# A perceiver block's cross attention: two of 32 bias units summed on GpSimd into the mask, twelve half accumulations per step on TensorE

## The edit

Units 0 and 1 of the 32 leave the chain. GpSimd computes them for the next step, on halves of 1024 columns: a multiply and add, a maximum with zero and multiply by the weight, and an addition into the mask tile, besides the old scaling of the mask, now made by halves too. These 14 operations per step stand behind the splits of slots 4 to 7 and 11 to 14. The chain has 60 half accumulations left: four per slot, but three in slots 0, 4, 8 and 12. TensorE makes the first one of each of the other twelve slots, VectorE makes 48. GpSimd prepares six diagonal matrices instead of four. The mask is loaded in two halves, in slots 2 and 10. For the first steps the prologue sums the two units with twelve operations on GpSimd.

```diff
@@ -16,8 +16,13 @@
 K = 32
 FILT = 512
 NB = T // 128
-UNITS = 2 * K
-BY_TENSOR = tuple(4 * j for j in range(1, NH, 2))
+NPOOL = 2
+PER_HALF = K - NPOOL
+UNITS = 2 * PER_HALF
+PER_SLOT = (3, 4, 4, 4, 3, 4, 4, 4)
+FIRST_OF = tuple(sum((2 * PER_SLOT)[:j]) for j in range(NH + 1))
+assert FIRST_OF[NH] == UNITS and FIRST_OF[NH // 2] == PER_HALF
+BY_TENSOR = tuple(FIRST_OF[j] for j in range(NH) if j % 8 in (1, 2, 3, 5, 6, 7))
 NDIAG = len(BY_TENSOR) // 2
...
-                if j == 8 and kind != LAST:
-
-                    sp.wait_ge(bias_added, at(s, UNITS, K + 1))
+                if j in (2, 10) and kind != LAST:
+
+                    half = j // 8
+                    sp.wait_ge(bias_added, at(s, UNITS, half * PER_HALF + 1))
                     b2 = snap(sp, (s + 2) % B)
-                    sp.dma_start(mask[:, :], mask_dram[bass.ds(b2, 1), :].to_broadcast([128, T])).then_inc(mask_loaded, 16)
+                    cols = slice(half * (T // 2), (half + 1) * (T // 2))
+                    sp.dma_start(mask[:, cols], mask_dram[bass.ds(b2, 1), cols].to_broadcast([128, T // 2])).then_inc(mask_in[half], 16)
...
+        MASK_WORK = {4: (0, (0, 1)), 5: (0, (2, 3)), 6: (0, (4,)), 7: (0, (5, 6)),
+                     11: (1, (0, 1)), 12: (1, (2, 3)), 13: (1, (4,)), 14: (1, (5, 6))}
+
+        def mask_op(kind, s, par, hf, op):
+
+            cols = slice(hf * (T // 2), (hf + 1) * (T // 2))
+            if op == 0:
+                pool.wait_ge(gw_pool_ready, at(s, 1, 1))
+                pool.wait_ge(mask_in[hf], at(s, 16, 16))
+            elif op == 1:
+                pool.wait_ge(side_next, at(s, 16, 16))
+            if kind != FIRST or hf or op:
+                pool.wait_ge(mask_step, at(s, 14, 7 * hf + op))
+            k = (op - 1) // 3
+            here = side[:, par * T + hf * (T // 2):par * T + (hf + 1) * (T // 2)]
+            if op == 0:
+                pool.sem_inc(pool_paced, 1)
+                ins = pool.tensor_scalar(mask[:, cols], mask[:, cols], gw_pool[:, 3 * K:3 * K + 1], Q_UP, ALU.add, ALU.mult)
+            elif op % 3 == 1:
+                pool.sem_inc(pool_paced, 1)
+                ins = pool.tensor_scalar(mask_unit[:, :], here, gw_pool[:, k:k + 1], gw_pool[:, K + k:K + k + 1],
+                                         ALU.mult, ALU.add)
+            elif op % 3 == 2:
+                pool.sem_inc(pool_paced, 1)
+                ins = pool.tensor_scalar(mask_unit[:, :], mask_unit[:, :], 0.0, gw_pool[:, 2 * K + k:2 * K + k + 1],
+                                         ALU.max, ALU.mult)
+            else:
+                ins = pool.tensor_tensor(mask[:, cols], mask[:, cols], mask_unit[:, :], ALU.add)
+            ins.then_inc(mask_step, 1)
...
-                    pool.tensor_copy(gw_pool[:, :], gw_all[:, bass.ds(lay * (4 * K) + 3 * K, 1)]).then_inc(bto_here, 1)
+                    if kind != FIRST:
+                        pool.wait_ge(mask_step, at(s, 14, 0))
+                        pool.sem_inc(pool_paced, 1)
+                    pool.tensor_copy(gw_pool[:, :], gw_all[:, bass.ds(lay * (4 * K), 3 * K + 1)]).then_inc(gw_pool_ready, 1)
                 if j == 0 and kind != LAST:
 
                     if kind != FIRST:
                         pool.wait_ge(bias_added, at(s, UNITS, 0))
                     pool.wait_ge(gw_dve_ready, at(s, 1, 1))
                     for n in range(NDIAG):
-                        k = BY_TENSOR[n]
+                        k = NPOOL + BY_TENSOR[n]
                         ins = pool.tensor_tensor(diag[:, n, :], ident[:, :], gw_dve[:, k:k + 1].to_broadcast([128, 128]), ALU.mult)
                     ins.then_inc(diag_ready, 1)
                 parts_of(kind, s, j)
-                if j == 10 and kind != LAST:
-                    pool.wait_ge(bto_here, at(s, 1, 1))
-                    pool.wait_ge(mask_loaded, at(s, 16, 48))
-                    pool.sem_inc(pool_paced, 1)
-                    pool.tensor_scalar(mask[:, :], mask[:, :], gw_pool[:, 0:1], Q_UP, ALU.add, ALU.mult).then_inc(mask_ready, 1)
+                if kind != LAST and j in MASK_WORK:
+                    hf, ops = MASK_WORK[j]
+                    for op in ops:
+                        mask_op(kind, s, par, hf, op)
...
-            half, k = m // K, m % K
-            if half == 0 and k == BY_TENSOR[0]:
+            half, n = m // PER_HALF, m % PER_HALF
+            if m == BY_TENSOR[0]:
                 pe.wait_ge(diag_ready, at(s, 1, 1))
             pe.wait_ge(unit_ready, at(s, UNITS, m + 1))
             pe.wait_ge(bias_added, at(s, UNITS, m))
             for lo in (0, 512):
-                mm = pe.matmul(ps_g[:, lo:lo + 512], diag[:, BY_TENSOR.index(k), :], unit[:, m % 4, lo:lo + 512],
+                mm = pe.matmul(ps_g[:, lo:lo + 512], diag[:, BY_TENSOR.index(n), :], unit[:, m % 4, lo:lo + 512],
                                start=False, stop=True, skip_group_check=True)
...
-                    if kind != LAST and 4 * j in BY_TENSOR:
-                        add_unit(kind, s, 4 * j)
+                    if kind != LAST and FIRST_OF[j] in BY_TENSOR:
+                        add_unit(kind, s, FIRST_OF[j])
...
-            half, k = (m // K) % 2, m % K
+            half, k = (m // PER_HALF) % 2, NPOOL + m % PER_HALF
             lo = (par if m >= UNITS else 1 - par) * T + half * (T // 2)
             act.activation(unit[:, m % 4, :], side[:, lo:lo + T // 2], ACT.Relu,
                            scale=gw_act[:, k:k + 1], bias=gw_act[:, K + k:K + k + 1]).then_inc(unit_ready, 1)
...
-                    for m in (4 * j + 2, 4 * j + 3):
+                    for m in range(FIRST_OF[j] + 2, FIRST_OF[j] + 4):
...
-                    for m in (4 * j + 4, 4 * j + 5):
+                    for m in range(FIRST_OF[j] + 4, FIRST_OF[j + 1] + 2):
...
-                half, k = m // K, m % K
+                half, k = m // PER_HALF, NPOOL + m % PER_HALF
                 lo, hi = half * (T // 2), (half + 1) * (T // 2)
                 dve.wait_ge(unit_ready, at(s, UNITS, m + 1))
                 if kind != FIRST or m:
@@ -567,9 +608,12 @@
                 if kind == FIRST and m == 0:
                     dve.wait_ge(opened, 1)
                 if m == 0:
-                    dve.wait_ge(mask_ready, at(s, 1, 2))
+                    if kind != FIRST:
+                        dve.wait_ge(mask_step, at(s, 14, 0))
+                    else:
+                        dve.wait_ge(mask_ready, 2)
                 dve.scalar_tensor_tensor(out=bias[:, 1 - par, lo:hi] if k == K - 1 else ps_g[:, :], in0=unit[:, m % 4, :],
-                                         scalar=gw_dve[:, k:k + 1], in1=mask[:, lo:hi] if k == 0 else ps_g[:, :],
+                                         scalar=gw_dve[:, k:k + 1], in1=mask[:, lo:hi] if k == NPOOL else ps_g[:, :],
                                          op0=ALU.mult, op1=ALU.add).then_inc(bias_added, 1)
...
-                    add_unit(4 * j)
-                    add_unit(4 * j + 1)
+                    for m in range(FIRST_OF[j], FIRST_OF[j] + 2):
+                        add_unit(m)
...
-                    add_unit(4 * j + 2)
-                    add_unit(4 * j + 3)
+                    for m in range(FIRST_OF[j] + 2, FIRST_OF[j + 1]):
+                        add_unit(m)
...
-                                   ALU.add, ALU.mult).then_inc(mask_ready, 1)
+                                   ALU.add, ALU.mult).then_inc(mask_ready if n == 0 else mask_second, 1)
...
+            pool.wait_ge(side_in[1], 16)
+            pool.wait_ge(gw_scaled, 1)
+            pool.wait_ge(mask_second, 1)
+            n = 0
+            for hf in range(2):
+                cols = slice(hf * (T // 2), (hf + 1) * (T // 2))
+                for k in range(NPOOL):
+                    pool.tensor_scalar(mask_unit[:, :], side[:, T + hf * (T // 2):T + (hf + 1) * (T // 2)],
+                                       gw_all[:, k:k + 1], gw_all[:, K + k:K + k + 1], ALU.mult, ALU.add).then_inc(unit_made, 1)
+                    pool.wait_ge(unit_made, n + 1)
+                    pool.tensor_scalar(mask_unit[:, :], mask_unit[:, :], 0.0, gw_all[:, 2 * K + k:2 * K + k + 1],
+                                       ALU.max, ALU.mult).then_inc(unit_made, 1)
+                    pool.wait_ge(unit_made, n + 2)
+                    pool.tensor_tensor(mask[:, cols], mask[:, cols], mask_unit[:, :], ALU.add).then_inc(unit_made, 1)
+                    pool.wait_ge(unit_made, n + 3)
+                    n += 3
+            pool.sem_inc(mask_ready, 1)
```

More of the change, by code:

```diff
@@ L133, in cross_attention @@
     gw_dve = sbuf(mem, "gw_dve", [128, K])
-    gw_pool = sbuf(mem, "gw_pool", [128, 1])
+    gw_pool = sbuf(mem, "gw_pool", [128, 3 * K + 1])
+    mask_unit = sbuf(mem, "mask_unit", [128, T // 2])
     bf1_t = sbuf(mem, "bf1_t", [128, L * FC])
@@ L197, in cross_attention @@
     sd_ready = sem("sd_ready")
-    bto_here = sem("bto_here")
+    gw_pool_ready, mask_step = sem("gw_pool_ready"), sem("mask_step")
```

(9 more changed lines are left out.)

## The program it belongs to

```python
hbias = jax.nn.relu(dist[..., None] @ Wth + bth)      # K = 32 units
qs_bias = (hbias @ Wto + bto)[..., 0]
logits = jnp.einsum('btnh,bfnh->bnft', k, q)
logits = logits + bias + qs_bias[:, None]
w = jax.nn.softmax(logits, axis=-1)
out = jnp.einsum('bnft,btnh->bfnh', w, v)
```

## Where the time went without the edit

| what | before |
|---|---|
| median of 3 runs | 2505.49 us |
| profiled execution: own time, span | 2507.21 us, 2505.3 us |
| TensorE products, busy | 2074.9 us (83%) |
| VectorE, busy | 2131.8 us (85%) |
| ScalarE, busy | 1887.3 us (75%) |
| GpSimd, busy | 1657.9 us (66%) |
| mean granted TensorE clock | 0.915 |

### One profiled run, no edit

How to read it: one execution, slowest core, us unless ns; L and a number is a source line. 1 busy time by engine, 2 the same in 40 slices (tenths; PEclk the granted TensorE clock), 3 DMA queues, 4 the chain that set the end, 5 groups by cost and what they waited for, 6 DMA issues and landing times. The chain is left out here.

```text
span 2505.3 us, 41386 instructions
## 1 busy us (share of the span) xinstructions
PE 2074.9 (83%) x12337; PEld 1362.6 (54%) x12337; DVE 2131.8 (85%) x3574; ACT 1887.3 (75%) x2027; POOL 1657.9 (66%) x688
## 2 busy tenths in 40 slices
PE   3868888888978888888888887888888897988679
PEld 3735555545545455555555554555555554555466
DVE  6989999988999899989998899989998999953352
ACT  5878788777978787877888787878878797843153
POOL 4347777677767677776777677777767776788200
PEclk8679999998989899998989899999999898999789
DMA  5658888887887889888788779888888888788300
GB/s 209 218 138 167 179 163 165 172 156 159 151 187 149 171 166 174 163 163 168 153 169 147 183 144 183 161 167 171 171 170 159 159 152 186 146 169 147 94 1 5
DMA packets 1111980, 391.76 MB, mean 156 GB/s; under 512 B 1076073, under 2 KB 1093690, under 8 KB 1100218
## 3 DMA queue, kind: packets, MB, share of 16 engines
q1 hardware_dynamic: 1107330, 388.60, 75.9%
q10 hardware_dynamic: 4408, 0.22, 0.1%
HBM read 107.46 MB, written 12.85 MB: 48 GB/s over the span
## 5 line engine op out<-in xcount | busy, mean ns | idle before, releaser
L473 ACT ACTIVATE unit<-side,gw_act 128x1024 f32<-128x1024 f32 x962 | 1139.2, 1231 | 62.4 <-DVE ps_g L571 32.3
L287 POOL TENSOR_TENSOR part<-probs,part 128x2048 f16<-128x2048 f32 x256 | 1045.8, 4085 | 20.5
L571 DVE SCALAR_TENSOR_TENSOR ps_g<-unit,gw_dve,ps_g 128x1024 f32<-128x1024 f32 x780 | 1003.2, 1286 | 65.7 <-PE ps_g L390 24.6
L376 PE MATMUL ps_u<-probs_t,ctx_h 128*128 128x256 f16 x6144 | 796.9, 283 | 27.8 <-DMA probs_t<-part 27.7
L492 ACT ACTIVATE probs<-probs,negmax 128x2048 f32<-128x2048 f32 x256 | 512.6, 2002 | 388.9 <-DVE negmax L625 387.0
L283 POOL CAST part<-probs 128x2048 f16<-128x2048 f32 x256 | 484.7, 1893 | 461.1 <-ACT probs L492 426.9
L376 PEld LDWEIGHTS ps_u<-probs_t,ctx_h 128*128 128x128 f16 x6144 | 625.1, 102 | 244.0 <-issue 130.7
L351 PE MATMUL ps_s<-ctx_t,q_t 128*128 (+1 forms) x3072 | 715.1, 383 | 27.7 <-DVE y_sum L589 14.8
L622 DVE CUSTOM_DVE_ANT_0 probs<-ps_s,bias 128x1024 f32<-128x1024 f32 x512 | 608.2, 1220 | 15.0 <-PE ps_s L351 7.9
L390 PE MATMUL ps_g<-unit,diag 128*128 128x512 f32 x480 | 308.1, 776 | 281.0 <-DVE ps_g L571 278.6
L351 PEld LDWEIGHTS ps_s<-ctx_t,q_t 128*128 128x128 f16 x3072 | 302.1, 99 | 349.0 <-issue 31.0
(11 more groups left out here) (203 smaller groups left out, 1355.7 us busy)
## 6 DMA issues: line engine op xcount, KB each, us to landing
side<-in_fside_BxSxS SPq DMA_DIRECT2D x17, 1024.0 KB, 8.7
mask<-in_mask_Bx1x1xS_ff SPq DMA_DIRECT2D x17, 1024.0 KB, 7.3
ctx_h<-ctx_parts SPq DMA_DIRECT2D x15, 1024.0 KB, 6.4
w_value<-value_weights SPq DMA_DIRECT2D x15, 1024.0 KB, 6.0
w_score<-score_weights SPq DMA_DIRECT2D x14, 1024.0 KB, 6.1
probs_t<-part SPq DMA_TRANSPOSE x512, 4.4
wf<-in_L_xattn_Wf SPq DMA_DIRECT2D x30, 256.0 KB
ctx_parts<-ctx_h SPq DMA_DIRECT2D x4, 1024.0 KB, 6.6
```

Of the source, the lines that this page charges most:

```text
L287: pool.tensor_tensor(part[:, j % 2, 1, :], probs[:, j % 2, :], part[:, j % 2, 0, :], ALU.subtract).then_inc(lower_part, 1)
L376: mm = pe.matmul(ps_u[:, 0:256], ctx_h[:, own, c_part, k, :], probs_t[:, par, p_part, k, :, :].rearrange("p h f -> p (h f)"), start=k == 0 ...
L473: act.activation(unit[:, m % 4, :], side[:, lo:lo + T // 2], ACT.Relu, scale=gw_act[:, k:k + 1], bias=gw_act[:, K + k:K + k + 1]).then_inc ...
L571: dve.scalar_tensor_tensor(out=bias[:, 1 - par, lo:hi] if k == K - 1 else ps_g[:, :], in0=unit[:, m % 4, :], scalar=gw_dve[:, k:k + 1], in ...
```

## Measured

Change in run time: +5.6%.

The changed kernel takes 2645.75 us, the median of 4 runs (2643.05 to 2648.53), against 2504.95 us before on the same chips. The ratio is 1.0563, with a 95% interval from 1.0544 to 1.0581: the kernel got slower by about 141 us.

What follows compares the result with a forecast made beforehand. VectorE was taken to bound the steps: 10.3 us off it, less about 4 us of charges, leaves about 6 us per step, 90 us over 15 steps, so 2505 - 90 = 2415 us, range 2370 to 2470 us.

Steps and rivals of the forecast that it cites:

- 16.1 us per step of added work: GpSimd, steps: eight half-width operations at 0.99 us and four additions at about 2.04 us, 16.1 us per step.
- Still fits: GpSimd, steps: about 117 us of work fits into a step of 130 us, though about 1 us behind for a while.
- eight accumulations, 10.3 us per step: VectorE, steps: eight of 56 accumulations of 1286 ns leave it, 10.3 us per step, all on the path.
- charges of 4 us for hand-offs, diagonals and a full TensorE: Steps: four new hand-offs cost 2 us, diagonals and one accumulation less ahead about 1 us, nearly full TensorE about 1 us.
- 5.2 us per step more for TensorE: TensorE, steps: four more accumulations, each two products of 0.65 us busy, so 1.3 us each and 5.2 us in all.
- The way to a slower kernel: Eight mask-work slots: late GpSimd splits delay transposes, 3 us each, 24 us per step, near 2710 us; slower in all 0.07.

## Afterwards

### Why the prediction was wrong

The forecast was 2415 us, faster by 90 us; the kernel takes 2645.75 us, slower by 141 us. The main cause is the work that the change puts on GpSimd in the steps. With that work left out of the steps the kernel takes 2380.74 us, so the two units in the steps cost 265 us, 17.6 us per step. The slow maximum alone accounts for over half: with the maximum made an addition, in the same instruction at the same place, the kernel takes 2506.47 us, 139 us less.

**The price of the maximum.** The forecast put 16.1 us per step of added work on GpSimd. It priced the eight one-input operations per step at 0.99 us, half of what one scaling of the mask by a sum and a product took over twice the columns. The four with product and sum took 1.20 us, near enough. The four with a maximum took 3.70 us. The additions of two tiles took 2.37 us for 2.04 us. In place of 16.1 us GpSimd got 29.1 us per step. This is the first step that failed, and it cost most: a duration was carried over from one pair of operations to another on the same engine, without a row that had a maximum in it. The forecast's own sum for GpSimd would have come to 128 to 132 us with the measured prices, as much as the 130 us of its step.

**"Still fits".** The forecast summed GpSimd's work, found about 117 us in a step of 130 us, and charged nothing for it. Even the cheap version wasn't free. With the maximum made an addition, 4 x (1.20 + 1.36 + 2.37) = 19.7 us of unit work moved the step from 127.9 to 136.3 us, 8.4 us. The next 9.4 us, those of the maximum, moved it from 136.3 to 145.5 us, 9.3 us. The second stretch costs about one microsecond for each on GpSimd. If the first does so too once the slack is used up, some 11 us per step were free; that is an estimate from two points. Another from them: had the prices of the forecast held, 16.1 us of work would have cost between 16.1 - 11.3 = 4.8 us and 16.1 / 19.7 of 8.4 us, 6.9 us, per step, and the kernel would have taken 2380.7 + 15 x 4.8 = 2453 us to 2380.7 + 15 x 6.9 = 2484 us. That would have been faster than before, and still above the forecast. So charging nothing is the second step that failed. The likely reason is that the split of each head, 5.98 us, must be done in its slot or soon after, for the transposes, TensorE's products and VectorE's next extremum hang on it. The work stood in slots 4 to 7 and 11 to 14, where GpSimd was busy 40.18 of 40.89 us over four slots.

**A second way.** Another way from GpSimd's work to a longer step was open, and no run tells the two apart. In the kernel with the addition for the maximum, five of VectorE's instructions per step, the copies of weights and rows, the sum `x_mid` and the two accumulations that start from the mask, took 11.1 us together, where they took 6.8 us without the units' work, so that 4.3 of the 8.4 us may be theirs. With the maximum they took 9.9 us, and the two copies among them 4.0 us for 0.7 us. The copies stand at the start of the step, and GpSimd's diagonals are made behind them. TensorE waited 7.2 us per step for the diagonals, for 3.5 us without the units' work.

**Burst or total.** Spreading the seven operations on the first half of the mask over seven slots, where they had stood in four, brought only 11.7 us (2634.01 us), 0.9 us per step. Those seven slots had 58 us of GpSimd's work in 60 us already, so there was nothing to even out.

**The prologue.** The forecast left it out. Its twelve operations on GpSimd run from 109.6 to 153.0 us, 10 us beyond VectorE's last instruction there, and the attention starts 12.9 us later. Without them the kernel took 2631.01 us, 14.7 us less.

**The chain.** Here the forecast's direction was right. It took eight accumulations, 10.3 us per step, off VectorE and kept 6 us of them after charges of 4 us for hand-offs, diagonals and a full TensorE. With GpSimd out of the way the step fell from 137.1 to 127.9 us, 9.2 us. The charges look too high, but TensorE's granted clock was also higher in those steps, 0.98 for 0.93 to 0.95, and what each of the two gave was not tried. With eight accumulations on TensorE and not twelve, the changed kernel got slower still, 2660.68 us. The forecast's 5.2 us per step more for TensorE came out by luck, as (385.2 - 308.1) / 15 = 5.1 us over the whole run. It took an accumulation for two records of TensorE's; the kernel before has 480 of them for 8 x 15 accumulations, four each. What made up for it is that the mean record went from 0.64 to 0.54 us.

**The way to a slower kernel** that the forecast named, late splits that hold back the transposes, did occur. TensorE's wait for transposed parts went from 27.7 to 179.0 us over the run; between 1000 and 2000 us it was 68.2 us, 18.8 us with the addition for the maximum and 5.9 us without the units' work. The forecast gave all slower kernels together a chance of 0.07, which was far too small. It had not questioned the price of the maximum.

### What to carry to other kernels

An engine that is 66% busy is not one with a third of a step to give away. Ask how much of its idle time is slack between a producer and a deadline in every slot, and price added work against that; here, by the estimate above, about 11 us were free of the 28 us that GpSimd was idle in a step of 127.9 us without the added work. Price each operation from a row with the same operation on the same engine. Where there is none, as for a maximum on GpSimd, measure it alone first, or move another piece of work there. And look at what the prologue must now do before the first step.

### What the runs showed of the hardware

GpSimd's `tensor_scalar` over 128x1024 takes, in the median, 1.12 to 1.20 us with sums and products alone, and 3.62 to 3.79 us with a maximum in it, as first or second operation, against an immediate or a per-row value. The Trainium skill says in "GPSIMD Engine Reference", section "Engine selection", that elementwise work with one input, with the maximum in its list, runs roughly at line rate there. The measurement says otherwise for the maximum: 3.70 us against 1.13 us for a sum in its place.

A VectorE instruction on operands in SBUF, the on-chip buffer, can last until the GpSimd instruction that runs at the time has ended. In the order of time of the changed kernel:

```profile
1315.81 1.89 POOL L322 CAST part<-probs 128x2048 f16<-128x2048 f32 x1
...
1316.19 1.55 DVE L676 TENSOR_SCALAR gw_dve<-gw_all 128x32 f32 x1
...
1317.79 4.07 POOL L326 TENSOR_TENSOR part<-probs,part 128x2048 f16<-128x2048 f32 x1
1317.96 3.98 DVE L681 TENSOR_SCALAR x_now<-x_all 128x128 f32 x1 [0.21 <-DVE gw_dve L676]
1322.22 1.29 DVE L615 SCALAR_TENSOR_TENSOR ps_g<-unit,gw_dve,mask 128x1024 f32<-128x1024 f32 x1 [0.28 <-DVE x_now L681]
```

VectorE's copy of 32 columns (weights) took 1.55 us and ended within 0.05 us of the cast on GpSimd (1317.74 and 1317.70 us). The one of 128 columns (rows) took 3.98 us and ended within 0.1 us of GpSimd's subtraction (1321.94 and 1321.86 us). In the first step, with GpSimd idle, the same two took 0.17 and 0.23 us. The Trainium skill's page "SBUF — State Buffer", section "SBUF: two separate sides", describes an exclusive lock on a port pair that both engines share, held for the whole instruction; the trace agrees, with these ends. Means between 1000 and 2000 us went from 730 to 1626 ns (weights), from 227 to 2375 ns (rows) and from 2192 to 3324 ns (the sum `x_mid`), once per step each, while the two accumulations from the mask went from 1828 to 1294 ns each. That is 0.90 + 2.15 + 1.13 - 1.07 = 3.1 us per step more on VectorE than before the change; how much of it reached the end wasn't tried. GpSimd loses too: in the prologue, beside VectorE's sums over 128x2048, three of its four products with a sum took 3.1 to 3.2 us, and the fourth, when VectorE had finished, 1.20 us.
